# Score products of an attention block contracted over all 128 rows instead of 96 and 97

## The diff under test

Both score products now contract over all 128 rows of `stack`. Rows 96 to 127 are cleared once at the start by GpSimd, one block for each of the two buffers. For the first product the row that holds the maxima must be zero again, so in each group SyncE's queue also carries a transfer of 8 KB of zeros into row 96, behind the first pair of maxima of the other buffer. The semaphore of the stack transfers counts it as a thirteenth.

```diff
@@ -130,6 +130,7 @@
         ident16 = sb("ident16", [P, P], BF16)
         ones = sb("ones", [P, HD])
         minus_ones = sb("minus_ones", [HEADS, TOK], BF16)
+        zeros = sb("zeros", [HEADS, TOK], BF16)
         pow_half = sb("pow_half", [P, COLS])
         pick32 = sb("pick32", [P, EXPERTS, P])
         pick = sb("pick", [P, EXPERTS, P], F32R)
@@ -218,7 +219,7 @@
         STACK_ROWS = 3 * HD + 1
         STACK_DMAS = 3 * QUAD
         EARLY_DMAS = 2
-        STACK_SIGNALS = 16 * STACK_DMAS
+        STACK_SIGNALS = 16 * (STACK_DMAS + 1)
 
         def stacked(it, u):
 
@@ -261,6 +262,10 @@
                                  qk_parts[j * HD:(j + 1) * HD, u, parts].rearrange("p n h t -> p n (h t)")
                                  ).then_inc(stack_in[u], 16)
 
+            def zero_maxima(u):
+
+                sp.dma_start(stack[3 * HD:STACK_ROWS, u, 0, :, :], zeros[:, :]).then_inc(stack_in[u], 16)
+
             def place_maxima(u, pair, n):
 
                 cut = slice(pair * TOK // 2, (pair + 1) * TOK // 2)
@@ -270,8 +275,10 @@
             for u in range(2):
                 load(1, u)
             sp.wait_ge(consts_ready, 1)
+            sp.wait_ge(rows_zeroed, 2)
             for u in range(2):
                 sp.dma_start(stack[3 * HD:STACK_ROWS, u, 1, :, :], minus_ones[:, :]).then_inc(minus_in, 16)
+                zero_maxima(u)
             sp.wait_ge(ring_dve, dve_read.prologue("Q1'"))
             build_stacks(0, 0, STACK_DMAS)
 
@@ -325,23 +333,30 @@
             nc.gpsimd.memset(ones[:, :], 1.0).then_inc(const_step, 1)
             nc.gpsimd.memset(minus_ones[:, :], -1.0).then_inc(const_step, 1)
             nc.gpsimd.memset(b2_raw[:, :], 0.0).then_inc(const_step, 1)
+            nc.gpsimd.memset(zeros[:, :], 0.0).then_inc(const_step, 1)
...
+            def zero_rows(u):
+                nc.gpsimd.memset(stack[3 * HD:P, u].rearrange("p n h t -> p (n h t)").bitcast(F32), 0.0).then_inc(rows_zeroed, 1)
+                pool.wait_ge(rows_zeroed, u + 1)
+
+            zero_rows(0)
 
...
@@ -376,6 +391,8 @@
                 add_bo(cols)
 
             deviation(0, 0, NORM_STEPS)
+            pool.wait_ge(norm_step, NORM_STEPS)
+            zero_rows(1)
             pool.wait_ge(small_in, 16 * 4)
             pool.wait_ge(xn_ready, 1)
             add_bo(xres[:, 0:COLS, :])
@@ -992,16 +1009,16 @@
 
                 cut = slice(c * P, (c + 1) * P)
                 for head in range(HEADS):
-                    last = nc.tensor.matmul(score_max[:, head, :], stack[0:3 * HD, u, 0, head, cut],
-                                            stack[0:3 * HD, u, 1, head, cut], start=True, stop=True)
+                    last = nc.tensor.matmul(score_max[:, head, :], stack[:, u, 0, head, cut],
+                                            stack[:, u, 1, head, cut], start=True, stop=True)
                 last.then_inc(smax_ready, 1)
 
             def scores_for_exp(u, c):
 
                 cut = slice(c * P, (c + 1) * P)
                 for head in range(HEADS):
-                    last = nc.tensor.matmul(score_exp[:, head, :], stack[0:STACK_ROWS, u, 1, head, cut],
-                                            stack[0:STACK_ROWS, u, 0, head, cut], start=True, stop=True)
+                    last = nc.tensor.matmul(score_exp[:, head, :], stack[:, u, 1, head, cut],
+                                            stack[:, u, 0, head, cut], start=True, stop=True)
                 last.then_inc(sexp_ready, 1)
 
             def values(u, c):
```

More of the change, by code:

```diff
@@ L193, in metaformer_block @@
         const_step, consts_ready = sem("const_step"), sem("consts_ready")
-        minus_in = sem("minus_in")
+        minus_in, rows_zeroed = sem("minus_in"), sem("rows_zeroed")
         w_hi_ready, dve_setup, pe_setup = sem("w_hi_ready"), sem("dve_setup"), sem("pe_setup")
@@ L327, in _ @@
             nc.gpsimd.memset(b2_raw[:, :], 0.0).then_inc(const_step, 1)
+            nc.gpsimd.memset(zeros[:, :], 0.0).then_inc(const_step, 1)
             for n, m in enumerate((ident, ident16)):
-                pool.wait_ge(const_step, 6 + n)
+                pool.wait_ge(const_step, 7 + n)
                 nc.gpsimd.affine_select(out=m[:, :], in_=m[:, :], compare_op=ALU.not_equal, fill=1.0, base=0,
                                         pattern=[[-1, P]], channel_multiplier=1).then_inc(const_step, 1)
-            pool.wait_ge(const_step, 8)
+            pool.wait_ge(const_step, 9)
             pool.sem_inc(consts_ready, 1)
+            def zero_rows(u):
+                nc.gpsimd.memset(stack[3 * HD:P, u].rearrange("p n h t -> p (n h t)").bitcast(F32), 0.0).then_inc(rows_zeroed, 1)
+                pool.wait_ge(rows_zeroed, u + 1)
+            zero_rows(0)
             def late_constants():
@@ L339, in late_constants @@
                 for n in range(2):
-                    pool.wait_ge(const_step, 8 + 1 + EXPERTS + n)
+                    pool.wait_ge(const_step, 9 + 1 + EXPERTS + n)
                     nc.gpsimd.affine_select(out=pick32[:, :, :], in_=pick32[:, :, :], compare_op=ALU.not_equal,
@@ L343, in late_constants @@
                                             channel_multiplier=1).then_inc(const_step, 1)
-                pool.wait_ge(const_step, 8 + 1 + EXPERTS + 2)
+                pool.wait_ge(const_step, 9 + 1 + EXPERTS + 2)
                 pool.sem_inc(consts_ready, 1)
```

## The computation

```python
x = x + conv(_ln_c(x))            # the attention half
#   Q, K, V = (x @ Wq), (x @ Wk), (x @ Wv)  -> (b, s, i, 8 heads, 32)
#   G = sigmoid(x @ Wg + bg)
#   scores = einsum('bsihd,btihd->bihst', Q, K) / sqrt(32)
#   attn = softmax(scores, axis=-1)
#   vals = G * einsum('bihst,btihd->bsihd', attn, V);  out = vals @ Wo + bo
t = t + ffn(_ln_t(t))             # 8 experts, the best 2 weighted, all computed
```

## Baseline

| | |
|---|---|
| measured time, median | 1080.12 us |
| profiled execution, its time | 1081.09 us |
| its span in the trace | 1078.6 us |
| TensorE busy (PE) | 1040.4 us, 96% |
| VectorE / ScalarE / GpSimd busy | 78% / 71% / 58% |
| stretch 300 to 560 us (attention): TensorE busy | 256.4 of 260 us |
| granted TensorE clock there, share of full speed | 1.00 |

### Profiler output for the unedited kernel

How to read it: one execution, slowest core, us unless ns; L and a number is a source line. 1 busy time by engine, 2 the same in 40 slices (tenths; PEclk the granted TensorE clock), 3 DMA queues, 4 the chain that set the end, 5 groups by cost and what they waited for, 6 DMA issues and landing times.

```text
span 1078.6 us, 28515 instructions
## 1 busy us (share of the span) xinstructions
PE 1040.4 (96%) x9313; PEld 823.0 (76%) x9313; DVE 837.4 (78%) x2194; ACT 766.5 (71%) x1379; POOL 621.0 (58%) x533
## 2 busy tenths in 40 slices
PE   3799999999999999999988999999999999999998
PEld 2577777777777777777766888888888888888886
DVE  5577777777787777777865888888888888888875
ACT  2477777777777777778765777777777777777775
POOL 5525344353352443534324778777877787778774
PEclk9899999999999999999998999999999999999999
DMA  3554534545445345454420000000000000000000
GB/s 93 137 121 100 124 97 109 127 97 117 109 98 135 93 113 122 102 118 105 93 61 1 11 20 20 10 19 19 19 10 19 19 19 10 19 19 19 10 20 29
DMA packets 44749, 69.72 MB, mean 65 GB/s; under 512 B 8176, under 2 KB 11952, under 8 KB 44720
## 3 DMA queue, kind: packets, MB, share of 16 engines
q1 hardware_dynamic: 44016, 69.15, 26.1%
q10 hardware_dynamic: 704, 0.20, 0.2%
HBM read 10.31 MB, written 8.39 MB: 17 GB/s over the span
## 4 chain that ended last, share of the span: by engine, by line
PE 91%; ACT 2%; DVE 2%; SPq 2%; DMA 2%; issue 1%; POOL 0%; DVEq 0%; POOLq 0%
PE bank L1228 16%; PE bank L963 12%; PE bank L964 11%; PE bank L965 11%; PE bank L1012 6%; PE bank L1003 5%; PE bank L1251 5%; PE bank L995 5%; PE bank L1029 5%; PE bank L1015 5%; SPq L260 2%; PE bank L969 2%; PE bank L1059 1%; PE bank L1235 1%; PE bank L1208 1%; PE bank L1069 1%
## 5 line engine op out<-in xcount | busy, mean ns | idle before, releaser
L415 POOL TENSOR_TENSOR scaled_lo<-scaled_h,scaled_hi 128x512 fp32r<-128x512 f32 x192 | 248.6, 1295 | 115.8 <-ACT scaled_hi L579 115.8
L591 ACT ACTIVATE act_h<-bank,b_col 128x512 f32<-128x512 f32 x256 | 176.4, 689 | 134.4 <-PE bank L965 134.4
L919 DVE TENSOR_TENSOR scaled_h<-act_h,bank 128x512 f32<-128x512 f32 x256 | 175.8, 687 | 75.5 <-ACT act_h L591 60.3
L350 POOL TENSOR_TENSOR rstd<-var_eps,pow_half 128x4 f32<-128x4 f32 x32 | 32.6, 1020 | 290.0 <-DVE var_eps L659 289.7
L963 PE MATMUL bank<-t_hi,w_hi 128*128 128x512 f32 x448 | 194.0, 433 | 5.4 <-DVE t_lo L672 4.0
L964 PE MATMUL bank<-t_lo,w_hi 128*128 128x512 f32 x448 | 178.3, 398 | 0.0
L965 PE MATMUL bank<-t_hi,w_lo 128*128 128x512 f32 x448 | 178.2, 398 | 0.0
L684 DVE TENSOR_REDUCE row_max<-bank 128x8 bf16<-128x1024 f32 x128 | 155.8, 1217 | 25.7 <-PE bank L995 25.7
L579 ACT ACTIVATE scaled_hi<-scaled_h 128x512 fp32r<-128x512 f32 x256 | 159.0, 621 | 0.2 <-DVE scaled_h L919 0.2
L492 ACT ACTIVATE prob<-bank 128x1024 f32<-128x1024 f32 x128 | 131.0, 1024 | 37.0 <-PE bank L1003 36.9
L678 DVE TENSOR_TENSOR qk_parts<-bank,qk_parts 128x512 bf16<-128x512 f32 x128 | 88.2, 689 | 77.3 <-ACT qk_parts L469 77.3
(11 more groups left out here) (118 smaller groups left out, 2218.7 us busy)
## 6 DMA issues: line engine op xcount, KB each, us to landing
stack<-qk_parts SPq DMA_DIRECT2D x384, 128.0 KB, 2.4
xres<-in_x_dram SPq DMA_DIRECT2D x32, 256.0 KB, 2.9
out_dram<-result SPq DMA_DIRECT2D x32, 256.0 KB, 2.0
stack<-max_t SPq DMA_DIRECT2D x64, 4.0 KB
w_raw<-in_L_ffn_w_dram SPq DMA_DIRECT2D x1, 512.0 KB
wqkvg<-in_L_ffn_w_dram SPq DMA_DIRECT2D x1, 512.0 KB
wqkvg<-in_L_conv_Wq_dram SPq DMA_DIRECT2D x1, 128.0 KB, 5.1
wqkvg<-in_L_conv_Wk_dram SPq DMA_DIRECT2D x1, 128.0 KB, 5.7
```

What stands on the lines that cost most here:

```text
L415: nc.gpsimd.tensor_tensor(scaled_lo[:, e % RING_H, :], scaled_h[:, e % RING_H, :], scaled_hi[:, e % RING_H, :].bitcast(F32), ALU.subtract) ...
L591: nc.scalar.activation(act_h[:, e % 2, :], h_bank[:, 1 - e % 2, :], ACT.Gelu, bias=b1_col[:, e:e + 1]).then_inc(act_ready, 1)
L919: nc.vector.tensor_tensor(scaled_h[:, e % RING_H, :], act_h[:, e % 2, :], cb_bank[:, e % 2, :], ALU.mult).then_inc(scaled_ready, 1)
```

## Forecast, written ahead of the run

TensorE was taken to bound the attention half (busy 256.4 of 260 us). 0 us for TensorE, 0 for the queue and 0 to 1 us for clearing, on 1080 us, gave 1080.5 us, range 1073 to 1086.

## Measured

New time over old: 1.0089, so slower.

The changed kernel takes 1089.74 us (median of 4 runs, 1088.57 to 1091.49) against 1079.84 us for the kernel before in the same comparison: a ratio of 1.0089, 95% interval 1.0066 to 1.0113. It is slower by 0.9%, outside the predicted range.

A forecast was written before the change was run, and what follows sets the result against it.

The forecast's parts named there:

- The depth is free: Score matmuls on TensorE: contracting over 128 rows changes neither their pace nor visible weight-load time, 0 us.
- GpSimd's clearing: At the start: two blocks cleared in some 3.8 us each, fitting before GpSimd is next needed, 0 to 1 us.
- The transfer of zeros: SyncE's queue, each group: second maxima go out 0.7 us later, still 2.1 us before their scores, 0 us.
- The rival named on the slower side: Attention half: later maxima miss their batch by 0.2 us in 32 groups, 1087 us; chance of slower 0.19.

## Afterwards

### Why the prediction was wrong

It forecast no difference, 1080.5 us; the kernel took 1089.74 us. The main cause: contracting over 128 rows neither saves nor costs anything that shows, and two helpers that were added for it made the core wait. A 3.51 us clearing on GpSimd held VectorE's first normalization for 3 us. A transfer of zeros in each group stood in SyncE's queue ahead of the ten transfers that fill `stack`, and so also ahead of the transfer of the second maxima, for which the second product of scores waits; in groups at both ends of the attention half these maxima came late. Without any transfer of zeros the kernel took 1083.35 us, 6.4 us less. With the zeros left out and the second clearing given to ScalarE, the kernel with 128 rows took 1079.56 us, a ratio of 1.0008 (0.9994 to 1.0022) to the kernel before. (Without the zeros the first product also carries the previous maxima, so these two kernels measure the cost and do not replace the change.)

- **The depth is free: right.** The prediction read it from 96 and 97 rows keeping the same pace (eight matmuls in 0.46 us), and from loads of 98 ns that hide behind the matmul before. With 128 rows the load is 98 ns again, and eight matmuls take 0.45 us. With the matmuls alone put back at 96 and 97 rows the kernel took 1088.54 us, with the ratio unchanged at 1.0089. The Trainium skill says in "TensorE: Matmul & The Clock Gate", section "LDWEIGHTS (loading the stationary operand)", that a weight load goes by the columns of the operand and not by the depth; the 98 ns at 96, 97 and 128 rows agree.
- **GpSimd's clearing: its length right, its price wrong.** The prediction priced a clearing at 3.8 us (3.51 measured) and checked that GpSimd itself would be free, so 0 to 1 us. The step that failed is that it looked only at the engine that does the clearing, and not at what its neighbour does in the same 3.5 us. VectorE's normalization began in the same instant and took 4.19 us in place of 1.11; the first transpose on TensorE moved from 11.74 to 14.67 us. With the second clearing moved to a later place on GpSimd the normalization was back at 1.11 us and the time at 1085.46 us. In that later place another of VectorE's operations took 3.38 us beside it; with the clearing on ScalarE the first normalization took 1.11 us. The Trainium skill says in "SBUF — State Buffer", section "SBUF: two separate sides", that VectorE, in its modes that use two ports, shares a pair of ports with GpSimd, which one of them holds for a whole instruction while the other is fully blocked. The traces agree with such a block: the first normalization ended at 13.0 us, 0.7 us after the clearing, and the operation held up later ended at 26.6 us, together with the clearing. In which mode VectorE's operations ran they do not show.
- **The transfer of zeros: right in the middle, wrong at the ends.** The prediction added its 0.7 us to the queue, found 2.1 us left between the issue of the second maxima and the scores that need them, and called it 0. From the seventh to the thirtieth of the 32 groups that held: +0.13 us over 383 us, if only just, for where TensorE did wait, near 107 and 524 us, the scores began 1.98 and 1.87 us after the issue of their maxima. The step that failed is that one group stood for all: the slack came from a single group at 316 us, whose ten stack transfers took 6.39 us. In the groups near the beginning and the end they take up to 7.7 us (and did before, up to 7.9), so there the maxima were already on the edge, and the extra transfer, 0.67 us and in one of the last groups 1.26 us, became waits: TensorE's idle time for maxima rose from 4.7 to 9.6 us. It was 6.8 and 7.5 us in two other kernels with the zeros in the same place, and 4.7 to 5.9 us in the four that moved them or left them out. With the zeros moved behind the second maxima it was 4.8 us and the time 1085.96 us; with no zeros at all 5.3 us and 1083.35 us.
- **The size at the end is only partly settled.** In the profiled execution the stretch from the thirtieth group on was 5.4 us longer. It had one wait of TensorE of 2.96 us, of which some 1.8 us came from one transfer of maxima that took longer than others (3.74 us from its issue to the scores, where 1.87 and 1.98 us were seen near 524 and 107 us), and behind it 3.3 us at a granted clock of 0.54, nearly all at the lower level of 1.2 GHz in place of 2.4; at the full clock the same work would have taken 1.5 us less, an estimate from these two figures. With the same transfers in the same places, the kernel with its matmuls back at 96 and 97 rows lost 2.8 us there and the one with the later clearing 1.1 us. Counted only up to the second group of the expert half, which no edit touches, the three lost 5.6, 1.8 and 2.3 us, the kernel with the zeros behind the maxima 1.0 us, and the three without zeros at most 0.3 us. So the late maxima are shown, and how much they cost varies from one execution to the next.
- **The rival named on the slower side came near in time, not in mechanism.** It had the later maxima miss their scores by 0.2 us in each of 32 groups, 1087 us. In fact 23 groups in the middle lost nothing, and 2.9 us of the 10.3 us by which the profiled span grew came before the first transpose on TensorE.

### What to carry to other kernels

Before adding a helper operation to an idle engine, look at what the engine beside it does in the same microseconds: GpSimd was free, and VectorE paid 3.1 us for its 3.51; ScalarE, idle too, did it at no cost that shows. Slack in a queue is read where it is smallest, here in groups near both ends, and not in the middle of the loop; a small transfer belongs behind the one that somebody waits for. And 96, 97 and 128 rows ran at the same pace here, so that the machinery for a full 128 could at best cost nothing.

### What was unexpected of the hardware

- A memset of 32 partitions on GpSimd stretched VectorE operations that touch none of its data: one on 128x4 elements took 3.38 us, where in the first group, without a memset beside it, it took 0.17 us (in the kernel before, beside shorter memsets, 0.43 us). Not every operation was held: the first clearing, from 3.38 to 6.89 us, overlapped VectorE's statistics at 5.66 us, which took 0.87 us as they did before, and three TENSOR_TENSORs from 6.57 us on, of 0.16 to 0.17 us. The normalization and the operation on 128x4 elements that were held are TENSOR_SCALARs.
- Issuing the same ten stack transfers took SyncE 6.4 us in the middle of the attention half and up to 7.9 us in groups near its ends, with and without the change. What makes it longer there was not tried.
